# A tower of convolution, recurrence and decision trees: sorting in chunks inside the tile loop, a new order between recurrence and trees, and earlier bias loads

**Trace summary.** The page is one execution under the profiler, slowest core; times in us unless marked ns, Lnnn a source line. Parts: engine busy times, 40 slices in busy tenths (PEclk is TensorE's granted clock), DMA queues, the critical chain, the costliest instruction groups (busy, mean ns, idle before and its releaser), DMA issues.

```text
span 130.9 us, 5425 instructions; the slowest of 8 cores (127.8 to 130.9 us)
## 1 busy us (share of the span) xinstructions
PE 111.8 (85%) x2172; PEld 87.1 (67%) x2172; DVE 94.0 (72%) x304; ACT 51.7 (40%) x213; POOL 60.8 (46%) x183
## 2 busy tenths in 40 slices
PE   5999978998996899995497399999999999999930
PEld 2336826777996899994496284676777677877620
DVE  1579476997995788861657979896699489928560
ACT  0753546997785678773341202440320122010000
POOL 7255139889970000008202875002498458746820
PEclk9999999999999999999959959999999999999998
DMA  3967487770492430000000000000000000000002
GB/s 43 179 181 222 111 178 172 162 172 20 113 243 71 111 83 5 5 8 5 4 11 10 6 11 3 0 0 5 0 0 5 0 0 5 0 10 0 0 10 65
DMA packets 9447, 7.29 MB, mean 56 GB/s; under 512 B 4650, under 2 KB 8010, under 8 KB 9418
## 3 DMA queue, kind: packets, MB, share of 16 engines
q1 hardware_dynamic: 8332, 6.86, 21.8%
q10 hardware_dynamic: 1086, 0.04, 0.5%
HBM read 6.59 MB, written 0.20 MB: 52 GB/s over the span
## 4 chain that ended last, share of the span: by engine, by line
PE 42%; DVE 25%; POOL 8%; SPq 7%; issue 6%; DMA 4%; ACT 4%; DVEq 0%; POOLq 0%; ACTq 0%
PE pairs L1326 40%; DMA b_raw<-biases_dram 3%; SPq L518 2%; DVE w_p L832 2%; DVE w_lo L760 2%; DMA ph<-phases_dram 2%; DVE w_f L985 1%; DVE w_f L1012 1%; SPq L492 1%; DVE weighed L1026 1%; SPq L506 1%; SPq L512 1%; DVE xt L904 1%; DVE w_p L827 1%; DVE x_p L732 1%
## 5 line engine op out<-in xcount | busy, mean ns | idle before, releaser
L1326 PE MATMUL pairs<-h_hi,w_hi 128*128 128x49 f16 x492 | 34.1, 185 | 1.3 <-ACT h_hi L1230 0.6
L1230 ACT ACTIVATE h_hi<-pairs 128x98 f16<-128x98 f32 x82 | 21.1, 258 | 16.2 <-PE pairs L1326 15.8
L1326 PE MATMUL pairs<-h_hi,w_lo 128*128 128x49 f16 x324 | 25.9, 185 | 1.7 <-issue 1.7
L1326 PEld LDWEIGHTS pairs<-h_hi,w_hi 128*128 128x128 f16 x492 | 25.1, 97 | 2.5 <-ACT h_hi L1230 1.2
L1326 PE MATMUL pairs<-h_lo,w_hi 128*128 128x49 f16 x324 | 22.8, 186 | 3.7 <-DVE h_lo L800 3.3
L1326 PEld LDWEIGHTS pairs<-h_lo,w_hi 128*128 128x128 f16 x324 | 17.0, 97 | 6.3 <-DVE h_lo L800 3.8
L1326 PE MATMUL pairs<-w_p,w_f 128*128 x144 | 19.0, 286 | 0.0
L800 DVE TENSOR_TENSOR h_lo<-h_f,h_hi 128x98 f16<-128x98 f32 x52 | 13.9, 268 | 6.7 <-ACT h_f L1232 5.2
L1326 PEld LDWEIGHTS pairs<-h_hi,w_lo 128*128 128x128 f16 x324 | 18.4, 97 | 0.3 <-issue 0.3
L1326 PEld LDWEIGHTS pairs<-w_p,w_f 128*128 128x128 f16 x144 | 12.7, 98 | 4.7
L1026 DVE TENSOR_TENSOR weighed<-pairs,coef 128x384 f32<-128x384 f32 x18 | 9.5, 550 | 8.7 <-POOL coef L442 6.8
(11 more groups left out here) (215 smaller groups left out, 250.2 us busy)
## 6 DMA issues: line engine op xcount, KB each, us to landing
w_f<-w_dram SPq DMA_DIRECT2D x4, 512.0 KB, 6.1
w_f<-w_dram SPq DMA_DIRECT2D x4, 256.0 KB, 4.3
early<-taps_dram SPq DMA_DIRECT2D x2, 256.0 KB, 6.5
early<-weights_dram SPq DMA_DIRECT2D x1, 512.0 KB, 8.4
w_f<-w_dram SPq DMA_DIRECT2D x4, 128.0 KB, 3.1
early<-weights_dram SPq DMA_DIRECT2D x1, 384.0 KB, 7.8
w2t_f<-w_top_dram SPq DMA_DIRECT2D x2, 192.0 KB, 4.1
w_f<-w_dram SPq DMA_DIRECT2D x6, 64.0 KB, 2.7
```

What stands on the lines that cost most here:

```text
L1230: a.activation(h_hi[l][:, :, to:to + SEG], z, ACT.Tanh, scale=1 / WSCALE).then_inc(hi_ready, 1)
L1326: return mm(z, w, x, start=start, stop=True, skip_group_check=True)
```

**Starting point.**

| | before |
|---|---|
| median of 3 runs | 131.93 us (131.3 to 134.78) |
| profiled execution | 132.64 us |
| its span on the slowest core | 130.9 us |
| spans of the eight cores | 127.8 to 130.9 us |
| granted TensorE clock, mean of a core | 0.956 to 0.978 |
| PE busy | 111.8 us (85%) |
| DVE busy | 94.0 us (72%) |
| POOL busy | 60.8 us (46%) |
| ACT busy | 51.7 us (40%) |

**Computes.**

```python
h = conv1d(x, w_real * cos(phases) - w_imag * sin(phases))     # (8, 735, 64), 16 taps
h = h + rnn(rnn(layernorm(h))) @ fc_w.T + fc_b                 # two tanh layers, 256 wide
u = layernorm(h).reshape(-1, 64)
node, out = 0, 0                                               # a tree of 8 levels, 255 nodes
for level in range(8):
    score = u @ w1s[node] + b1s[node]
    out = out + gelu(abs(score)) * (u @ w2s[node] + b2s[node])
    node = 2 * node + 1 + (score > 0)
return h + out
```

**Modification.**

- The slot tiles are sorted in chunks of 1, 2, 3 and 3 tiles. Chunks 0 and 1 are sorted ahead of the tile loop, chunks 2 and 3 inside it, in tiles 1 and 3. Masks, path scores and coefficients follow the chunks; GpSimd takes the coefficients of chunks 0 and 1 before its first sum.
- Between recurrence and trees, the variances and the first batch's decisions move into the last gaps of the recurrence, and batch 1's rows go ahead of batch 2's output. GpSimd chooses the first batch's buckets before the last reciprocal roots, and the buckets of batches 1 and 2 together. The agreement test, four instructions, is spread behind the last decisions. Two comparisons replace a comparison and a subtraction.
- On SyncE's queue the b2 loads go ahead of the second half of the level-5 weights and the b1 loads right behind them.
- TensorE's filler matmuls of 128 columns (26, 8 and 16 of them) become fillers of 512 columns (9, 3, 4 and 5).

```diff
@@ -53,11 +53,17 @@
 ABOVE = 2 ** TOP - 1
 SLOT_TILES = (TILES * P + GROUPS * (P - 1)) // P
 SLOTS = SLOT_TILES * P
-CHUNK = 3
-CHUNKS = SLOT_TILES // CHUNK
-CSLOTS = CHUNK * P
-assert SLOT_TILES == CHUNK * CHUNKS
+SIZES = (1, 2, 3, 3)
+CHUNKS = len(SIZES)
+STARTS = [sum(SIZES[:c]) for c in range(CHUNKS)]
+CHUNK_OF = [c for c, n in enumerate(SIZES) for _ in range(n)]
+LARGEST = max(SIZES)
+assert sum(SIZES) == SLOT_TILES
+MASK_PARTS = (1, 2, 2, 2)
+FIRST_MASK = [sum(MASK_PARTS[:c]) for c in range(CHUNKS)]
+N_MASKS = sum(MASK_PARTS)
 POOL_SUMS = (0, 1, 3, 4, 6, 7)
...
@@ -83,8 +89,9 @@
 TILE_AT = tuple((r + 1) % TILES for r in range(TILES))
 BATCHES = tuple(slice(r, r + 2) for r in range(0, TILES, 2))
 N_BIAS_LOADS = 2 * 14
-FC_AT, TURNED_AT, SCORED_AT = (38, 43), (42, None), (44, None)
-ROWS_GAPS = (((39, 0), (39, 1), (40, 0), (40, 1), (41, 0), (41, 1)), ((44, 0), (44, 1), (45, 1)))
+FC_AT, TURNED_AT, SCORED_AT = (38, 43), (42, None), (43, None)
+ROWS_GAPS = (((39, 0), (39, 1), (40, 0), (40, 1), (41, 0), (41, 1)), ((43, 1), (44, 0), (44, 1)))
+WAYS_GAP = (44, 1)
 WSCALE = 256.0
 WROWS = CH + 2
 EPS = 1e-5
@@ -100,7 +107,7 @@
 WEIGHED = 3
 UNSORT_LAG = 2
 AWAKE_FIRST = (18, 10, 10, 2)
-AWAKE = (26, 8, 16)
+AWAKE = (9, 3, 4, 5)
 
 def packed_at(sizes):
 
...
         p_slots = pairs45
         p_out, p_sc = banks[6], banks[7]
-        p_sort = [pairs23, pairs01, pairs45]
-        p_keep = [pairs67, pairs23] + [pairs45] * (2 * CHUNKS - 2)
+        p_sort = [pairs23, pairs01, pairs45, pairs45]
         p_y = [pairs23, pairs01]
 
         s_phases, s_biases, s_b2load, s_pool, s_trig, s_sin, s_wconv, s_xhi = [sem(n) for n in (
...
@@ -519,8 +549,10 @@
                                      nodes[TOP + 31 + 2 * d4 + d5:TOP + 63:4, :]).then_inc(s_b2load, 16)
 
             load_w2_at(5, 0, (None, None))
+            node_bias_rows(slice(0, B_COLS), b2_rows)
             load_w2_at(5, 1, (FIRST + 3, FIRST + 7))
-            node_bias_rows(slice(0, B_COLS), b2_rows)
+            with nc.allow_non_contiguous_dma(reason="a bias of each node"):
+                node_bias_rows(slice(B_COLS, B_PLACE), b1_rows)
             load_w2_at(4, 0, (ROUGH - 1, ROUGH + 1))
             load_w2_at(4, 1, (ROUGH + 3, ROUGH + 5))
             load_w2_at(3, 0, (ROUGH + 7, ROUGH + 8))
@@ -528,8 +560,6 @@
             load_w2_at(2, 0, (ROUGH + 11, ROUGH + 11))
             load_w2_at(2, 1, (ROUGH + 12, ROUGH + 12))
             load_w2_middle(ROUGH + 13)
-            with nc.allow_non_contiguous_dma(reason="a bias of each node"):
-                node_bias_rows(slice(B_COLS, B_PLACE), b1_rows)
             sp.wait_ge(s_bp, 2)
             for half in range(2):
                 for place in range(PLACES):
...
@@ -672,14 +702,19 @@
             def ways(batch):
                 pool.wait_ge(s["ways_ready"], batch + 1)
 
-            for batch in range(len(BATCHES)):
-                reciprocal_roots(batch)
-            for batch in range(2):
-                ways(batch)
-                choose_group(pool, link, s, batch, "pool")
-                choose_bucket(pool, link, s, batch, "pool")
+            reciprocal_roots(0)
+            reciprocal_roots(1)
+            ways(0)
+            choose_group(pool, s, 0, "pool")
+            pool.wait_ge(s["group_by_pool"], 1)
+            choose_bucket(pool, link, s, places_of(0), "pool")
+            reciprocal_roots(2)
+            ways(1)
+            choose_group(pool, s, 1, "pool")
+            pool.wait_ge(s["group_by_pool"], 2)
+            ways(2)
             pool.wait_ge(s["group_by_dve"], 1)
-            choose_bucket(pool, link, s, 2, "pool")
+            choose_bucket(pool, link, s, slice(places_of(1).start, places_of(2).stop), "pool")
 
             def choose(c):
                 pool.wait_ge(s["path_ways_ready"], c + 1)
...
@@ -688,8 +723,11 @@
                 coefficients(pool, s, c)
 
             for j, i in enumerate(POOL_SUMS):
-                if j % 2 == 0:
-                    choose(j // 2)
+                if i == 0:
+                    choose(0)
+                    choose(1)
+                elif i in STARTS[2:]:
+                    choose(STARTS.index(i))
                 pool.wait_ge(s["weighed_ready"], 2 * i + 2)
                 half = A_PLACES
                 first = pool.tensor_tensor(summed[:, :, :], weighed[:, i % WEIGHED, 0:half, :],
...
@@ -905,6 +943,26 @@
                                                   ALU.mult, ALU.subtract)
                 last.then_inc(s["xt_ready"], 1)
 
+            def ways_above(s, batch):
+
+                dve.wait_ge(s["scores_done"], batch + 1)
+                scores = p_above[batch].rearrange("p (t n) -> p t n", n=ABOVE)
+                for side, op in enumerate((ALU.is_le, ALU.is_gt)):
+                    last = v.tensor_scalar(way_a[:, places_of(batch), :, side], scores, 0.0, None, op)
+                return last
+
+            def ways_under(s, batch):
+
+                js = places_of(batch)
+                v.tensor_scalar(way_g[:, js.start * GROUPS:js.stop * GROUPS, :, 1],
+                                p_sub[batch].rearrange("p (t n) -> p t n", n=DECIDED), 0.0, None,
+                                ALU.is_gt).then_inc(s["ways_ready"], 1)
+
+            def token_ways(s, batch):
+
+                ways_above(s, batch)
+                ways_under(s, batch)
+
             def behind_a_low(turn, l):
 
                 s = ends[0]
...
@@ -915,7 +973,10 @@
                     if stage == 1:
                         return row_statistics(batch)
                     if stage == 2:
-                        return row_variances(s, batch)
+                        row_variances(s, batch)
+                        if (turn, l) == WAYS_GAP:
+                            token_ways(s, 0)
+                        return
                     if stage == 3:
                         return centred_rows(batch)
                     if stage == 4:
...
@@ -977,11 +1033,10 @@
                     p_rank[:, 0:TILES * GROUPS].rearrange("p (t g) -> p t g", g=GROUPS), ALU.mult, ALU.add))
                 link(v.tensor_tensor(places[:, :, :], places[:, :, :], group[:, :, :], ALU.mult))
                 link(v.tensor_reduce(slot[:, :], places[:, :, :], AX.X, ALU.add))
-                v.tensor_copy(slot_h[:, :], slot[:, :]).then_inc(s["slots_ready"], 1)
 
             def bring(s, c, j):
 
-                here = slice(c * CSLOTS, (c + 1) * CSLOTS)
+                here = slots_of(c)
                 v.tensor_scalar(to_slot[:, j, here], slot_no[:, here], slot[:, j:j + 1], None,
                                 ALU.is_equal).then_inc(s["to_slot_ready"], 1)
 
@@ -994,9 +1049,9 @@
 
             def sorted_rows(s, c):
 
-                here = slice(c * CSLOTS, (c + 1) * CSLOTS)
+                here = slots_of(c)
                 dve.wait_ge(s["sorted_done"], c + 1)
-                v.tensor_copy(xb[:, here], p_sort[c][:, 512:512 + CSLOTS]).then_inc(s["xb_ready"], 1)
+                v.tensor_copy(xb[:, here], p_sort[c][:, 512:512 + SIZES[c] * P]).then_inc(s["xb_ready"], 1)
                 dve.wait_ge(s["xb_ready"], c + 1)
                 for side in range(SIDES):
                     last = v.tensor_copy(xs[side * CH:(side + 1) * CH, 1, here], xb[0:CH, here])
...
@@ -1065,21 +1119,23 @@
                     link(v.tensor_tensor(guess, guess, square[:, tiles], ALU.mult))
 
             s = ends[0]
-            token_ways(s, 0)
+            centred_rows(1)
+            high_rows(s, 1)
             samples_and_output(s, 2)
             row_statistics(2)
             row_variances(s, 2)
-            centred_rows(1)
+            low_rows(s, 1)
             centred_rows(2)
-            for batch in (1, 2):
-                high_rows(s, batch)
-                low_rows(s, batch)
-            agreement()
+            high_rows(s, 2)
+            low_rows(s, 2)
             dve.wait_ge(s_pool, N_POOL_SETUP)
             token_ways(s, 1)
-            token_ways(s, 2)
-            dve.wait_ge(s["ways_ready"], 3)
-            choose_group(v, link, s, 2, "dve")
+            agreement(0)
+            link(ways_above(s, 2))
+            choose_group(v, s, 2, "dve")
+            ways_under(s, 2)
+            agreement(1)
+            agreement(2)
             dve.wait_ge(s["group_by_pool"], 2)
             dve.wait_ge(s["group_by_dve"], 1)
             slots_of_tokens(s)
...
@@ -1108,43 +1164,66 @@
 
                 for j in range(TILES):
                     bring(s, 0, j)
+                    if j == 0:
+                        v.tensor_copy(slot_h[:, :], slot[:, :]).then_inc(s["slots_ready"], 1)
                     slot_tile_groups(s, j)
+                if run == 0:
+                    agreement(3)
+                for j in range(HALF):
+                    bring(s, 1, j)
                 if run == 0:
                     dve.wait_ge(s_count, 1)
                     v.tensor_scalar(more[0:1, 0:1], p_agree, P * 2 * KH * (SEG - 1) - 0.5, float(SEG),
```

(228 more changed lines are left out.)

89 lines of the change are left out of this document (36 added, 53 removed).

**After the run.** New time over old: 1.0277, so slower.

| | before | after |
|---|---|---|
| median | 132.03 us (131.3 to 134.78, 4 runs) | 136.5 us (134.83 to 137.19, 4 runs) |
| ratio to before | 1 | 1.0277, 95% interval 1.0204 to 1.0349 |
| profiled execution | 132.64 us | 137.15 us |
| its span on the slowest core | 130.9 us (core 3) | 135.4 us (core 7) |
| spans of the eight cores | 127.8 to 130.9 us | 131.0 to 135.4 us |

The change made the kernel slower. Disturbed runs (two of the four after, the profiled one among them) are left out of the ratio, which is therefore smaller than that of the medians. `slot_h` is VectorE's copy of every token's slot, the last step before the gather; after the change it stands behind the gather's first comparison, some 0.2 us later. "The output" is the start of VectorE's addition into `y_out`. The last three rows are read from the timelines of all eight cores.

What follows compares the result with a forecast made beforehand. The prediction saw the recurrence held up once by late node biases and TensorE as the bound in gather and tile loop. It summed 3.0 + 0.5 + 0.8 - 0.6 = 3.7 us, from 131.93 to 128.2 us, range 126.0 to 130.8.

Steps and rivals of the forecast that it cites:

- gather and tile loop: Gather and tile loop: TensorE the bound, no work saved, only idle time shifted; 0.6 us lost.
- the first unsorting: Tile loop: the first unsorting, already 0.21 us late, may wait over 1 us behind two chunks' coefficients.
- Recurrence: Recurrence: earlier node biases end GpSimd's wait and VectorE's 3.40 us stall; about 3.0 us saved, plus 0.5 us for the clock.
- The low clock behind the wait: Recurrence, just after the stall: TensorE's mean granted clock 0.61 for 4 us, against 1.00 before; 0.5 us credited.
- a line on the others: Recurrence: other cores may stall less than the profiled, slowest one, so the gain could be smaller; no size given.
- Between recurrence and trees: Between recurrence and trees: two batches' variances and first decisions move ahead, agreement work behind the last decision; 0.8 us saved.
- The way to the other side: Recurrence and loop: moved bias loads delay weight loads, recurrence stalls, loop loses 3 us to late coefficients; about 134.8 us.

**Why the prediction was wrong.**

The forecast was 128.2 us, 2.8% faster; measured was a ratio of 1.0277, 2.8% slower.

**Main cause.** The loss comes from sorting in chunks of 1, 2, 3 and 3 inside the tile loop. With that and its order of work undone, and the bias loads, the new stage and the fillers kept, the kernel took 131.16 us, ratio 0.9928 (0.989 to 0.9966). TensorE was already full from the gather to the output: 46.4 of 48.1 us busy. The chunks take no work from it (46.9 us after), they move about 4 us of sorting and spreading behind tile 0. Tile 0 starts 2 to 3 us sooner, but from the gather to the output TensorE is then left waiting about 5 us in all, where it had waited 2, and on most cores a clock at its lower level for part of the gather adds about 1 us.

**Step that failed most: gather and tile loop, forecast 0.6 us lost, measured 3.4 us at the full clock and 4.3 to 4.6 us on the six other cores** (51.9, and 52.7 to 53.1, from the copy of the slots to the output, against 48.4 with the chunks undone). That no work is saved was right. That idle time is only shifted was not: TensorE's idle time there grew from 2.1 us with the chunks undone to 5.0 us, and the 0.6 us put down for it was not worked out from rows. Of the 3.4 us, 3.0 are waits of TensorE that the kernel without the chunks doesn't have:

- 1.3 us: the spreading of chunk 3 waits for rows that VectorE copies only after it has waited for tile 3's coefficients. The prediction didn't see it. Moving the copy ahead took the stretch from tile 0's upper products to the output from 46.3 to 45.05 us on every core.
- 1.2 us more for GpSimd's sums, 0.8 at the first unsorting, where the sums are brought back into token order (1.0 against 0.2), and 0.4 at the last. The prediction named the first and thought it could be over 1 us, as it was, but its sum has 0.6 us for the whole stage. Yet it is not a cost by itself: with unsorting one more tile behind, the wait went and 1.1 us for the masks of chunk 2 came instead, and the stretch stayed at 45.0 us. By the order of its rows, what bounds that place is VectorE's chain from the coefficients of chunk 1 over weighing and the next 0/1 matrices to the masks; no run changed that chain.
- 0.5 us more in waits for the first 0/1 matrices of the gather.

The other 0.4 to 0.5 us is TensorE's busy time, in more and smaller matmuls.

**The clock.** It was not in the sum for the gather. In the changed kernel six of eight cores show a granted clock of 0.50 to 0.9 in two-microsecond windows there; with the chunks undone all eight stay at 1.00. On core 0 TensorE had been busy for 1.43 of the two microseconds before the fall, but core 1 kept the full clock through two with 1.05, so what decides it is open. The windows at 0.50 are the level of 1.2 GHz. That the chunked gather brings the dip about rests on these executions, one of each kernel; two variants that keep the chunks had it on four and on two of eight cores. The Trainium skill says in "TensorE: Matmul & The Clock Gate", section "Part 1: The HAM clock gate", that the gate is either at the half or at the full rate; the trace agrees, with 0.50 and 1.00 and, in windows that hold a change, values between.

**Recurrence, forecast 3.5 us gained.** The step was that the late node biases hold up GpSimd, and so VectorE and the recurrence, for 3.40 us. The mechanism was right: with the loads alone moved the wait was at most 0.2 us on every core. The size was not: in the profiled execution the wait stood on two of eight cores only (3.4 and 2.8 us; at most 0.3 on the others), and the metric is the slowest core. The low clock behind the wait, down to 0.50 on these two cores, went with it: 1.00 on all eight from 58 to 70 us. The six others ended the recurrence at 66.3 to 67.7 us without it, the two at 68.3 and 69.6, so at most some 2 us lay between the slowest core and the next one without the wait. With the loads alone moved the kernel took 131.43 against 132.08 us, ratio 0.9964 (0.9916 to 1.0012). The prediction had read one core and added a line on the others without putting it into the sum. In the profiled execution after the change the slowest core ended its recurrence at 69.3 us without any such wait, the seven others at 65.4 to 67.5; it was behind early on, as its first wait of VectorE for a reciprocal root ended at 19.9 us and those of the others at 17.2 to 18.2. What held it up there is open.

**Between recurrence and trees, forecast 0.8 us gained, measured 0.2.** From VectorE's last rounding part to its first step behind the ranks it takes 7.3 us on every core, 7.5 before. GpSimd now chooses the first batch's buckets ahead of the last reciprocal roots, and these end up where they were; core 7 after:

```profile
71.38 0.17 DVE L922 TENSOR_SCALAR rs<-mv 128x2 f32<-128x2 f32 x1
...
71.75 0.49 POOL L451 TENSOR_TENSOR xt<-halved 128x16 f16<-128x16 f16 x2
72.21 0.70 POOL L700 TENSOR_TENSOR rs<-rs,mhalf 128x2 f32<-128x2 f32 x1
...
73.02 0.43 DVE L935 TENSOR_TENSOR xt<-xn,rs 128x256 f16<-128x256 f32 x1 [0.84 <-POOL rs L700]
```

VectorE has the variances at 71.55 us, GpSimd is still at the buckets, and VectorE waits 0.84 us. The last batch's rows start 3.7 us after the recurrence's last rounding part, 3.6 us before the change. That moving the roots ahead of the buckets would give the rest was not tried.

**The way to the other side** in the prediction was a loop that loses 3 us to late coefficients and a recurrence that stalls on weight loads pushed back, at 134.8 us. The first half is close in size to what happened; for the second the run with the loads alone shows no sign. Its chance of 0.05 was far too small, as it asked for both, while the loop alone was enough once the other gains came to less than 1 us.

**What to carry to other kernels.**

Where one engine is full through two stages, cutting the first into chunks so that the second starts sooner gains nothing but that engine's idle time, here under 2 us of 48, and can open new waits; count that idle time first. When work moves into a loop, write down for each engine the order in which it meets its waits: a copy behind a wait that it doesn't need cost 1.3 us here, and a wait that is removed is worth only what the next one in line leaves. A stall seen on the slowest core of eight is worth, at most, the distance to the next core that doesn't have it.

**What the hardware showed.**

In the new loop instructions of VectorE and GpSimd took longer where they overlapped. On core 4 after the change a comparison of VectorE that takes 0.41 us took 1.16 us while GpSimd made an addition that took 1.64 us, 1.00 us for the one before it:

```profile
91.44 1.00 POOL L733 TENSOR_TENSOR summed<-weighed 128x384 f32<-128x384 f32 x1
...
95.61 1.64 POOL L733 TENSOR_TENSOR summed<-weighed 128x384 f32<-128x384 f32 x1
...
96.31 1.16 DVE L1047 TENSOR_SCALAR early<-slots_b,slot_p 128x768 f16<-128x768 f16 x1
```

The Trainium skill says in "GPSIMD Engine Reference", section "2. Architecture", that GpSimd's one read and one write port of the on-chip memory are shared with VectorE; these rows agree, and no run here separates the shared ports from other causes. The two copies of chunk 3's rows took 1.35 us beside GpSimd's sum, and 0.52 us when they came while GpSimd's instructions were a fifth of a microsecond each, in the run with these copies ahead of the weighing of tile 3.
